# Spread queries and keys: the rows of a part laid every sixth partition

## The edit

A load wrote partitions 16g to 16g + 15; it now writes partitions g, g + 6, ..., g + 90. Queries and keys are laid in the same order, so the 96 rows of a score matmul hold the same products in another order. The sources, the sizes and the order of the DMAs are as before.

```diff
@@ spread_parts
         for g in groups:
             part = (Q_PARTS, K_PARTS)[side][g]
-            sp.dma_start((qe, ke)[side][16 * g:16 * g + 16, :, :].rearrange("d (c m) n -> d c (m n)", c=2),
+            sp.dma_start((qe, ke)[side][g:96:6, :, :].rearrange("d (c m) n -> d c (m n)", c=2),
                          scratch[part, side].rearrange("c (d m) n -> d c (m n)", m=8)).then_inc(done, 16)
```

## The computation

```python
h = _L0_tok_ref(x, ...)                       # (32, 256, 64)
h = jnp.concatenate([h, txt], axis=1)         # (32, 384, 64)
h = h + _L0_attn_ref(_layernorm(h, axis=-1), ...)
# in _L0_attn_ref, with H = 8, DH = 16:
q = (x @ Wq).reshape(b, n, 2 * H, DH).transpose(0, 2, 1, 3) * scale
k = k.reshape(b, n, 2 * H, DH).transpose(0, 2, 1, 3)
dots = jnp.einsum('bhid,bhjd->bhij', q, k)
attn = jax.nn.softmax(dots, axis=-1)
```

## Baseline

| what | value |
|---|---|
| time, median of 3 | 455.32 us (455.23 to 455.86) |
| the profiled execution | 455.68 us, span 453.9 us on its slowest core (449.4 to 453.9) |
| PE, DVE, ACT, POOL busy | 81%, 69%, 57%, 29% of the span |
| mean granted TensorE clock, slowest core | 0.903 |
| loads into n_qe / n_ke, issue to landing | median 5.4 / 7.9 us, 12 each, 192 KB each |
| loads into a_qe / a_ke, issue to landing | median 6.6 / 8.4 us, 12 each, 192 KB each |

### One profiled run, no edit

One profiled execution on the slowest core, in us unless ns is written; L12 is line 12 of the kernel. 1 busy time (PEld: TensorE's weight loads), 2 busy tenths in 40 slices (PEclk: granted clock), 3 DMA queues, 4 the chain that ended last, 5 costly groups with the idle time before them and its releaser, 6 DMA issues. The chain is left out here.

```text
span 453.9 us, 8233 instructions; the slowest of 8 cores (449.4 to 453.9 us)
## 1 busy us (share of the span) xinstructions
PE 369.1 (81%) x2968; PEld 197.3 (43%) x2968; DVE 313.7 (69%) x654; ACT 258.9 (57%) x686; POOL 131.0 (29%) x97
## 2 busy tenths in 40 slices
PE   2777988713999989999899997989757979889995
PEld 1112133101666656666566665657233333233332
DVE  1745977824787889988898888997963651656232
ACT  2352215503799968988789986886612363337341
POOL 1294361700330024670456501391521000110000
PEclk9969569955799989999999998999957899899998
DMA  8982101980059201970049300000000005000700
GB/s 183 338 322 78 57 1 35 141 138 1 20 112 157 28 2 55 161 102 2 9 102 161 46 1 1 2 2 1 1 0 0 2 1 130 12 0 4 156 1 18
DMA packets 12972, 29.35 MB, mean 65 GB/s; under 512 B 3556, under 2 KB 9732, under 8 KB 12420
## 3 DMA queue, kind: packets, MB, share of 16 engines
q1 hardware_dynamic: 12932, 28.83, 29.9%
HBM read 23.66 MB, written 5.16 MB: 64 GB/s over the span
## 5 line engine op out<-in xcount | busy, mean ns | idle before, releaser
L1073 ACT ACTIVATE a_e<-a_s,a_nmx 128x384 f32<-128x384 f32 x192 | 111.1, 593 | 15.4 <-DVE a_nmx L1170 15.2
L1170 DVE TENSOR_REDUCE a_nmx<-a_s 128x2 f32<-128x768 f32 x96 | 91.2, 951 | 10.5 <-PE a_s L914 10.1
L924 PE MATMUL a_t<-w,a_e 128*128 128x128 f32 x576 | 86.9, 283 | 8.6 <-DVE a_dt L1198 7.0
L924 PEld LDWEIGHTS a_t<-w,a_e 128*128 128x128 f32 x576 | 68.9, 145 | 29.2 <-DVE a_dt L1198 11.4
L1198 DVE COPY a_dt<-a_t 128x384 f32<-128x384 f32 x96 | 51.8, 540 | 0.5 <-PE a_t L924 0.3
L1081 ACT COPY a_dt<-a_t 128x384 f32<-128x384 f32 x96 | 47.5, 495 | 7.2 <-PE a_t L924 7.0
L1815 ACT ACTIVATE k_gl<-k_l 128x768 f32<-128x768 f32 x36 | 29.0, 811 | 30.5 <-PE k_l L1739 30.5
L1073 ACT ACTIVATION_READ_ACCUMULATOR a_e<-a_s,a_nmx 128x1 f32 x192 | 41.2, 215 | 0.0
L914 PE MATMUL a_s<-n_ke,n_qe 96*128 96x384 bf16 x96 | 25.6, 352 | 17.8 <-SPq L838 12.9
L1739 PE MATMUL k_l<-k_hTr,w 64*128 64x384 f32 x144 | 33.2, 540 | 2.5 <-ACT k_gl L1815 1.5
L1748 PE MATMUL k_a<-k_gl,w 128*64 128x384 f32 x144 | 31.4, 520 | 0.0
(11 more groups left out here) (373 smaller groups left out, 646.5 us busy)
## 6 DMA issues: line engine op xcount, KB each, us to landing
w<-pack_dram SPq DMA_DIRECT2D x1, 3478.0 KB, 29.1
n_scratch<-n_parts SPq DMA_DIRECT2D x12, 288.0 KB, 2.8
k_wb<-k_gates SPq DMA_DIRECT2D x8, 384.0 KB, 6.7
n_qe<-n_scratch SPq DMA_DIRECT2D x12, 192.0 KB, 5.4
n_ke<-n_scratch SPq DMA_DIRECT2D x12, 192.0 KB, 7.9
a_qe<-n_scratch SPq DMA_DIRECT2D x12, 192.0 KB, 6.6
a_ke<-n_scratch SPq DMA_DIRECT2D x12, 192.0 KB, 8.4
x_r<-x_dram SPq DMA_DIRECT2D x4, 512.0 KB, 10.1
```

The lines of the kernel that those rows point to most:

```text
L924: mm = pe.transpose(t_ps[m][:, 128 * j:128 * j + 128], E[u % 3][:, m, 128 * j:128 * j + 128], W("ident"))
L1073: a = act.activation(E[u % 3][:, m, :], s_ps[u % 2][:, m, 0:L], ACT.Exp, bias=nmx[:, u % 4, m:m + 1], accum_out=Z[k][:, u, m:m + 1])
L1170: v.tensor_reduce(nmx[:, u % 4, :], s_ps[u % 2][:, :, 0:L], AX_X, ALU.max, negate=True).then_inc(s["mx"], 1)
```

## Expected

The first image's query and key loads, in a serial DMA chain, were taken to bound the start of attention. Phase gains of about 4, 2.5 and 1 us, less issue cost, made 7 us: 448.3 us, range 445 to 453.

## Measured

The kernel now needs 1.8% less time.

The kernel takes 447.49 us (446.74 to 447.92), against 455.27 us before in the same comparison: ratio 0.9824, 95% interval 0.9807 to 0.9841. That is 7.8 us less, and inside the range. The profiled execution's span on its slowest core is 445.4 us in place of 453.9.

What follows compares the result with a forecast made beforehand.

Steps and rivals of the forecast that it cites:

- That this chain bounds the kernel there, and nothing else: Before the first image's attention: TensorE waits 12.9 us for its query and key loads, behind serial DMAs.
- the tokenizer's own end: Tokenizer stage's last addition, starting at 94.36 us: its end near 94.8 us would not be reached by the shortened load chain.
- That a load to 16 neighbouring partitions is slow for its destination, and spread rows go twice as fast: Query and key loads: narrow partition groups slow packets to 117 GB/s; sixteen rows over 96 partitions write about twice as fast.
- any step: Later rival reading, all loads: any destination step but 1 gives 255 to 261 GB/s and 22.9% queue share; no chance given.
- a wider span: Later rival reading, all loads: partition span counts; 32 instead of 91 brings a third to half the gain; no chance given.
- The sum: First image's load chain: three phases give back about 4, 2.5 and 1 us, together 7.5 of the 12.9 us wait.
- a row for taking less in the first phase: First phase, six loads: stores issued by 83.2 us cannot have landed before about 86, so about 4 us is gained.
- The issue cost: Load issue in the chain: about 0.45 us per load, a little lost, taking 7.5 us down to 7.
- The strongest way to a slower kernel that the prediction named: Loads: DRAM scratch reads set the pace, spaced rows cost more per descriptor; 0.5 us per phase, 457 us; slower 0.03.
- The total: Whole kernel: 7 us less, to 448.3 us, range 445 to 453; faster 0.87.
- That the later images' loads give nothing: Loads of images after the first: they end long before their scores, so they give no gain.

## Review

### Why the prediction was right, and which of its terms were off

**The main cause.** The first image's loads of queries and keys stand in a chain of DMAs that the attention stage waits for, and the change makes them about twice as fast (255 GB/s against 124 with the DMA engines fully busy): only the destination partitions differ, and the rates of four layouts fit a load that is held back by how few of the ways into on-chip memory it reaches. With the change in the first image's loads alone the kernel took 448.0 us, with it in the other three images' loads alone 455.5, with both 447.5, without it 455.3. TensorE's wait before the first score matmul was 12.9 us before, 4.9 with the change in the first image alone, 12.5 with it in the others alone.

**That this chain bounds the kernel there, and nothing else: right, with little to spare.** The prediction held that the tokenizer's own end, near 94.8 us, would still come before the loads. It does: the last addition ends at 95.4 us, the last load (issued at 93.60 us, 3.1 us to landing) lands near 96.7, and the first score starts at 99.4 us in place of 106.7. So of the 4.9 us that TensorE still waits only about 1.3 us can be had from faster loads; from the landing to the first score pass 2.7 us, as before the change (2.6).

**That a load to 16 neighbouring partitions is slow for its destination, and spread rows go twice as fast: right, and now with its rule.** In the stretch from 82 to 84 us the slowest core moved 124 GB/s before and 255 after, with the same packets. The prediction left open what about the spread does it. With every second of 32 partitions the stretch had 206 GB/s and the kernel took 448.7 us; with every fourth of 64 (for four groups of six) 203 GB/s and 448.7 us. On all eight cores the four layouts had 114 to 135, 191 to 209, 197 to 223 and 232 to 255 GB/s. Neither "any step" nor "a wider span" fits both. What fits: partitions share their way in by fours, and again with the four that lie 32 further on. Then 16 neighbouring rows have 4 ways, the steps of 2 and 4 have 8 with two rows each, and with every sixth row two or three pairs of rows share and the others have a way alone. The Trainium skill, page "SBUF — State Buffer", section "Door 1: The DMA port swizzle", states this map: 0..15 reaches 4 ports, 0..31 reaches 8 and 0..63 the same 8, and partition 64 begins the other eight. By its figures at 1 MiB the first two give 104 and 189 GB/s; the traces have 124 and 206 in that stretch, a ratio of 1.7 beside 1.8 by the Trainium skill's figures. That partitions from 64 on have ways of their own was not tried by itself; without it every sixth row would have 8 ways too, and its lead (255 against 206) no source in this map.

**The sum: right, each term near, two of them in part by luck.** The chain has three phases: six loads with the middle parts' stores behind them, four loads with the low parts' stores, and the last two loads. About 4 us were forecast to be given back in the first, 2.5 in the second, 1 in the last; 3.9, 2.9 and 1.2 were measured from issue to issue. Loads at 1.7 us each, halved, would give 5, 3.4 and 1.7; the prediction had a row for taking less in the first phase, none in the other two. The chain is serial three times over: the next parts' loads wait for their stores, and those stood in the queue behind the loads. So faster loads also bring the stores down sooner: SyncE waited 12.3 us for them before and 3.6 after. From the issue of the last load to the first score was 7.2 us (99.55 to 106.74) and is 5.8 (93.60 to 99.40), while 6.8 us of the 7.9 are in the two phases with stores.

**The issue cost: mis-sized.** The prediction priced the issue of a load at about 0.45 us, near what it was before, and took off half a microsecond in all. The issue of a load rose from about 0.42 to 0.58 us, with steps of 2 and 4 as well as 6. Six loads take 1.0 us longer to issue (2.76 to 3.78 us). The chain, this cost included, is still 7.9 us shorter, where 7 were forecast, so the transfers gave more than forecast and hid it in the total; how much of the dearer issue lay on the path was not measured. The strongest way to a slower kernel that the prediction named joined a dearer issue, which came, with a pace set by the reads from DRAM. That pace does not hold: the reads are the same in all of these kernels, and the rate went from 124 to 255 GB/s.

**The total.** 7.0 us were forecast, 7.8 measured. The first score comes 7.3 us earlier on the slowest core and 7.0 to 8.8 us, 7.7 in the mean, on the eight. With the change in the later images' loads alone the ratio was 1.0002, interval 0.9993 to 1.0012, so they show no gain of their own. What single cores differ by after the first score goes with the clock. On the slowest core the attention stage took 228.9 us before and 227.3 after; TensorE was busy in it for 201.0 and 199.4 us with the same matmuls, at a mean granted clock of 0.94 and 0.95. On another core the stage became longer, 225.8 to 227.2 us, with 197.6 and 199.3 us busy at 0.96 and 0.95. Why the clock differs was not tested.

**That the later images' loads give nothing: right.** In the kernel before, those of the second image moved data until about 150 us, and the scores that read them began at 155.5 us; with the change in the later loads alone the kernel took 455.5 us.

### What to carry to other kernels

When a load writes few partitions while many DMA engines serve it, count how many groups of four partitions it reaches, and count two groups 32 partitions apart in the same half of 64 as one. Interleaving the destinations of several small loads costs only a dearer issue (0.58 us each here, 0.42 before) if the consumer does not mind the order of rows, as a contraction over partitions does not. Read the gain only where the load is waited for: here a quarter of the loads gave all of it that the runs can tell (448.0 us, against 447.5 with all of them). In a queue, look also at what stands behind the loads: the stores of the next parts waited as well. And look at what ends next: here the tokenizer's own end stands 1.3 us before the last load's landing, so a still faster load would give little more.

### What the runs showed of the hardware beyond what was expected

- A DMA with a stepped destination holds SyncE's sequencer longer than one with neighbouring rows: 0.58 us against 0.42 each, with a step of 2, 4 or 6 alike.
- The DMA share is no measure of work done. At shares of 1.01 to 1.05 loads of the same packets moved at 124, 206, 203 or 255 GB/s, by the partitions they were bound for. It looks as if an engine that waits for a way in counts as busy.
- A layout with a step of 4 over 64 partitions (for four of its six groups) was no faster than one with a step of 2 over 32: 203 GB/s against 206 from 82 to 84 us, 448.7 us both.
